# Cross attention and a routed FFN: four parts of 16 batches, scatters between the two halves of O, moved side work, and gates on pairs of gathered rows

**Profile.** One profiled execution on the slowest core, in us unless ns is written; L12 is line 12 of the kernel. 1 busy time (PEld: TensorE's weight loads), 2 busy tenths in 40 slices (PEclk: granted clock), 3 DMA queues, 4 the chain that ended last, 5 costly groups with the idle time before them and its releaser, 6 DMA issues. The chain is left out here.

```text
span 1056.0 us, 28889 instructions
## 1 busy us (share of the span) xinstructions
PE 956.4 (91%) x9838; PEld 799.0 (76%) x9838; DVE 836.7 (79%) x1903; ACT 646.9 (61%) x1354; POOL 749.9 (71%) x1122
## 2 busy tenths in 40 slices
PE   7899999999999999999999999987799979999960
PEld 6677777878787887877878878776698848997750
DVE  5898989989998999998999899898465425655761
ACT  4776779878777777766777877765244324444310
POOL 5345456667778778667777877877655387688887
PEclk9999999999999999999999999998899979999995
DMA  9164223252433333233244332354256545568531
GB/s 271 43 198 76 47 53 63 47 156 57 81 60 75 65 68 73 57 64 76 57 89 90 64 76 58 82 142 84 73 169 186 142 125 158 151 168 171 144 119 60
DMA packets 222733, 106.55 MB, mean 101 GB/s; under 512 B 160464, under 2 KB 214384, under 8 KB 221456
## 3 DMA queue, kind: packets, MB, share of 16 engines
q1 hardware_dynamic: 214400, 87.91, 35.6%
q0 software_dynamic: 8192, 16.79, 5.9%
HBM read 38.59 MB, written 34.60 MB: 69 GB/s over the span
## 5 line engine op out<-in xcount | busy, mean ns | idle before, releaser
L536 POOL TENSOR_TENSOR O_lo<-O,O_hi 128x512 f16<-128x512 f32 x128 | 145.7, 1158 | 160.8 <-ACT O_hi L706 160.8
L1034 DVE TENSOR_TENSOR pt_lo<-Q,pt_hi 77x512 f16<-77x512 f32 x256 | 163.9, 679 | 37.7 <-ACT pt_hi L698 37.0
L483 POOL DMA_INDIRECT xs<-x2cat,pos x128 | 133.3, 1042 | 47.7 <-issue 45.2
L592 POOL DMA_INDIRECT ctx_raw<-ys,pos_y x128 | 130.0, 1015 | 46.6 <-issue 20.5
L698 ACT ACTIVATE pt_hi<-Q 77x512 f16<-77x512 f32 x256 | 144.5, 590 | 27.2 <-PE Q L1281 26.7
L674 ACT ACTIVATE v_hi<-W,sc 77x512 f16<-77x512 f32 x128 | 87.8, 687 | 116.9 <-PE W L1147 112.3
L1281 PE MATMUL Q<-ident,P 128*77 128x128 f32 x1024 | 147.0, 277 | 1.5 <-ACT P L681 0.8
L1213 PE MATMUL S<-G,xTm 128*128 128x462 f32 (+1 forms) x384 | 143.2, 508 | 0.0
L1268 PE MATMUL S<-v_hi,pt_hi 96*128 96x65 f16 x1024 | 110.6, 197 | 29.6 <-DVE P L1003 26.5
L1268 PEld LDWEIGHTS S<-v_hi,pt_hi 96*128 96x128 f16 x1024 | 94.4, 97 | 50.2 <-DVE P L1003 45.2
L1281 PEld LDWEIGHTS Q<-ident,P 128*77 128x77 f32 x1024 | 121.1, 148 | 2.6 <-issue 1.5
(11 more groups left out here) (256 smaller groups left out, 2909.2 us busy)
## 6 DMA issues: line engine op xcount, KB each, us to landing
ys<-ysb SPq DMA_DIRECT2D x44, 256.0 KB
xg_early<-xs SPq DMA_DIRECT2D x60, 128.0 KB
xp<-x2cat SPq DMA_DIRECT2D x64, 64.0 KB, 1.9
y_out<-X SPq DMA_DIRECT2D x16, 256.0 KB
xg_late<-xs SPq DMA_DIRECT2D x28, 128.0 KB
xs<-zero_in SPq DMA_DIRECT2D x24, 128.0 KB, 2.5
X<-x_in SPq DMA_DIRECT2D x1, 2240.0 KB, 8.3
xs<-x2cat,pos POOLq DMA_INDIRECT x128, 2.3
```

The lines of the kernel that those rows point to most:

```text
L483: pool.indirect_dma_start(out=xs_d[batch_part(b)][:, :], out_offset=index(pos, b, k), in_=x2cat[:, b % RING, :], in_offset=None).then_inc( ...
L536: pool.tensor_tensor(O_lo[:, half_], O[:, (t + 1) % 2, half_], O_hi[:, half_], ALU.subtract).then_inc(s["p_Olo"], 1)
L592: pool.indirect_dma_start(out=Yr[:, u % YR, i * D:(i + 1) * D], out_offset=None, in_=ys_d[batch_part(b)][:, :], in_offset=index(pos_y, b, ...
L1034: dve.tensor_tensor(pt_lo[0:NK, j % 2, c * 512:(c + 1) * 512], QB[q_bank(j, c)][0:NK, :], pt_hi[0:NK, j % 2, c * 512:(c + 1) * 512], ALU.s ...
```

**Starting point.**

| | before |
|---|---|
| time, median of 3 | 1058.4 us (1058.39 to 1060.32) |
| profiled execution | 1057.89 us, span 1056.0 us |
| TensorE busy | 956.4 us (91%) |
| VectorE busy | 836.7 us (79%) |
| GpSimd busy | 749.9 us (71%) |
| ScalarE busy | 646.9 us (61%) |
| TensorE busy in 50 us, 100 to 700 us | 47.1 to 49.4 us |
| TensorE busy in the last 56 us | 20.4 us |

**Reference program.**

```python
def attn(query, context):                       # 16 heads of 64
    q = query @ w_q; k, v = split(context @ w_kv)
    attn = softmax(q k^T * SCALE)               # per head, 128 x 77
    return (attn @ v) @ w_out + b_out
def ffn(x2):                                    # 8 experts, 128 -> 176 -> 128, the best 2 for each row
    logits = x2 @ router_w.T; the gate of a chosen expert is its logit
    for e in range(8):
        out += gate[:, e] * ((silu(x2 @ w1[e].T) * (x2 @ w3[e].T)) @ w2[e].T)
    return out + (silu(x2 @ sw1.T) * (x2 @ sw3.T)) @ sw2.T     # shared expert
x = x + attn(layernorm(x), ctx)
x = x + ffn(layernorm(x))
```

**Patch.**

- The parts are 16, 16, 16, 16 batches; each has 12 routed steps, 48 in all. The pieces of a part's tables are put in slots whose number modulo 8 is 1 to 4, and into any slot after 64.
- GpSimd issues a slot's two scatters after the first half of O_hi is there and ahead of both O_lo halves.
- The subtraction that makes `cg_lo` moves from VectorE to GpSimd. VectorE's tables and weight maxima come ahead of the last two pieces of `pt_lo` rather than behind them.
- x is loaded in 15 pieces of 3 or 4 batches in place of two large ones; the zeros of a part are written in a slot of its own.
- A gate product takes two gathered row sets (256 columns) behind every second gather. VectorE's adds are placed 1.5 steps apart in place of 1.65.

```diff
+XQ = list(range(XP[2], XP[3], 3)) + list(range(XP[3], NB, 4)) + [NB]
+X_AT = [4 + k for k in range(6)] + [16, 17] + [19 + k for k in range(7)]
...
-PART = [24, 24, 16]
+PART = [16, 16, 16, 16]
...
-        TAIL = max(NB + S_SCATTER, TAB_SLOT[-1] + TAB_PIECES)
+        TAB_AT = []
+        for first in TAB_SLOT:
+            first = max(first, TAB_AT[-1][-1] + 1 if TAB_AT else 0)
+            TAB_AT.append([t for t in range(first, NB + 6 * CB) if t % CB in (1, 2, 3, 4) or t > NB][:TAB_PIECES])
+        TAIL = max(NB + S_SCATTER, TAB_AT[-1][-1] + 1)
...
-        SET_PACE, SET_AGE = 1.65, 5
+        SET_PACE, SET_AGE = 1.5, 5
...
+            def load_x(k):
+                lo, hi = XQ[k], XQ[k + 1]
+                sp.wait_ge(s["amax_f_done"], 3)
...
+                sp.dma_start(X[:, lo:hi, :], x_d[:, lo:hi, :]).then_inc(s[f"ld_x{2 + k % 2}"], 16)
...
-                    i = t - TAB_SLOT[p] - TAB_PIECES + 2
+                    i = t - TAB_AT[p][8] - 2
...
+            def context_low(t):
+                pool.wait_ge(s["a_cg"], (t + 8) // GB)
+                pool.tensor_tensor(cg_lo[:, :], ctx_raw[:, (t + 4) * NK:(t + 4 + GB) * NK], cg_hi[:, :].bitcast(F),
+                                   ALU.subtract).then_inc(s["p_cg"], 1)
...
                 if on(t, 1, NB + 1):
+                    pool.wait_ge(s["a_Ohi"], 2 * (t - 1) + 1)
+                scatters(t)
+                if on(t, 1, NB + 1):
                     O_low(t)
-                scatters(t)
+                if on(t + 1, 0, NB - GB) and t % GB == GB - 1:
+                    context_low(t + 1)
...
-                rows = Yr[:, u % YR, i * D:(i + 1) * D]
-                pool.tensor_tensor(rows, rows, best[:, b // CB, col:col + 1].broadcast_to([128, D]),
-                                   ALU.mult).then_inc(s["p_gate"], 1)
+                rows = Yr[:, u % YR, i * D:(i + 2) * D].rearrange("p (i n) -> p i n", n=D)
+                gates = best[:, b // CB, col:col + 2].unsqueeze(2).broadcast_to([128, 2, D])
+                pool.tensor_tensor(rows, rows, gates, ALU.mult).then_inc(s["p_gate"], 1)
...
-                    if u >= GATE_AGE:
-                        gate_row(u - GATE_AGE, i)
+                    if u >= GATE_AGE and i % 2 == 1:
+                        gate_rows(u - GATE_AGE, i - 1)
...
-                if on(t + 1, FIRST, NB - GB) and j == GB - 1:
-                    context_low(t + 1)
-                if on(t, 0, NB):
-                    pt_low(2); pt_low(3)
...
                 for p in range(NP):
-                    if on(t - TAB_SLOT[p], 0, TAB_PIECES):
-                        tables(p, t - TAB_SLOT[p])
+                    if t in TAB_AT[p]:
+                        tables(p, TAB_AT[p].index(t))
+                if on(t, 0, NB):
+                    pt_low(2); pt_low(3)
```

More of the change, by code:

```diff
@@ L59 @@
 S_CHOOSE, S_PLACE, S_SCATTER = CB + 5, CB + 9, CB + 11
-S_AMAX, S_W13 = 8, 11
+S_AMAX, S_W13 = 9, 12
 def program(nc, x_d, ctx_d, wq_d, wk_d, wv_d, wo_d, bo_d, rw_d, w1_d, w3_d, w2_d,
@@ L195, in program @@
         names = ("ld_x0 ld_x1 ld_x2 ld_x3 ld_ctx0 ld_ctx1 ld_ctx2 ld_qk0 ld_qk1 ld_wv ld_wo ld_w1 ld_w3 ld_id "
-                 "ld_w2e ld_w2 ld_kc ld_hc zs zx0 zx1 zx2 st_out "
+                 "ld_w2e ld_w2 ld_kc ld_hc zs zx0 zx1 zx2 zx3 st_out "
                  "amax_zero amax_done amax_all m_turn m_low m_wide m_pow scale_step wv_lo_done "
@@ L203, in program @@
                  "p_ve p_rstd p_xb p_xln p_x2f p_x2lo p_lg p_M p_pos p_step p_Olo "
-                 "d_pick p_base p_gate "
+                 "d_pick p_base p_gate p_cg "
                  "f_T e_T f_C f_A f_B f_y e_hC e_hA e_X e_add g_sC g_sA g_y "
@@ L234, in x_bank, with x_loaded @@
             return QB[(5 * t + 2) % 2] if t < NB else QB[1]
+        def x_loaded(eng, b):
+            k = max([k for k in range(len(X_AT)) if XQ[k] <= b], default=None)
+            if k is None:
+                eng.wait_ge(s["ld_x0" if b < XP[1] else "ld_x1"], 16)
+            else:
+                eng.wait_ge(s[f"ld_x{2 + k % 2}"], 16 * (k // 2 + 1))
         SOONER = 2
@@ L342, in store_rows @@
                 sp.dma_start(xp_d[b * NQ:(b + 1) * NQ, :], x2cat[:, b % RING, :]).then_inc(s[f"xp{b % 4}"], 16)
+            def load_x(k):
+                lo, hi = XQ[k], XQ[k + 1]
+                sp.wait_ge(s["amax_f_done"], 3)
+                if lo >= XP[3]:
+                    sp.wait_ge(s["wo_lo_done"], 1)
+                if lo >= XP[3] + H * DH // D:
+                    sp.wait_ge(s["w13_lo_done"], 4)
+                if k >= 2:
+                    sp.wait_ge(s[f"ld_x{2 + k % 2}"], 16 * (k // 2))
+                sp.dma_start(X[:, lo:hi, :], x_d[:, lo:hi, :]).then_inc(s[f"ld_x{2 + k % 2}"], 16)
             EDGE_SLOTS = 4
@@ L399, in _ @@
             for t in range(1, LAST + 1):
[L400 to L408, removed]
+                if t in (10, 12, 14, 16)[:NP]:
+                    sp.dma_start(xs_d[(t - 10) // 2][E * CAP:E * CAP + E * GRAN, :], zero_d).then_inc(s["zs"], 16)
                 if on(t, 1, NB + 1):
@@ L412, in _ @@
                     store_rows(t - 4)
+                if t in X_AT:
+                    load_x(X_AT.index(t))
                 clear_edges(t)
@@ L526, in logits_out @@
                 pool.tensor_copy(lgc[:, b // CB % 2, b % CB, :], xTm[:, (t + 1) % 2, T_LG:T_RK]).then_inc(s["p_lg"], 1)
-            def x_loaded(eng, b):
-                eng.wait_ge(s[f"ld_x{max(k for k in range(4) if XP[k] <= b)}"], 16)
             def O_low(t):
@@ L593, in gather, with gate_rows @@
                                         in_offset=index(pos_y, b, k)).then_inc(s[f"ga{u % YR}"], 16)
-            def gate_row(u, i):
+            def gate_rows(u, i):
                 b, k = u // 2 * GB + i, u % 2
@@ L787, in _, with first_context_low @@
         def _(dve):
[L788 to L791, removed]
+            def first_context_low():
+                dve.wait_ge(s["a_cg"], 1)
+                dve.tensor_tensor(cg_lo[:, :], ctx_raw[:, 0:GB * NK], cg_hi[:, :].bitcast(F), ALU.subtract).then_inc(s["d_cg"], 1)
             def largest_of(k):
@@ L809, in _ @@
                 if q == 1:
-                    context_low(FIRST)
+                    first_context_low()
                 if q == 2:
@@ L879, in moments @@
                 if one:
-                    dve.wait_ge(s[f"ld_x{max(k for k in range(4) if XP[k] <= t + 2)}"], 16)
+                    x_loaded(dve, t + 2)
                     last = dve.bn_stats(bn[:, 0, :], X[:, t + 2, :])
@@ L948, in tables @@
                     dve.wait_ge(s["p_pos"], c + 1)
+                    wait(dve, "d_posy", p)
                     step(dve.tensor_tensor(cnt, base[:, c + 1, :], k[:, K_CAP:K_CAP + E], ALU.subtract))
@@ L1035, in pt_low @@
                                       pt_hi[0:NK, j % 2, c * 512:(c + 1) * 512], ALU.subtract).then_inc(s["d_PTlo"], 1)
-                if on(t, 3, NB + 3):
+                if on(t, 3, LAST):
                     residual(t - 1)
@@ L1048, in slot @@
                     pt_low(0); pt_low(1)
-                if on(t, -2, NB + 3):
+                if on(t, -2, LAST + 1):
                     moments(t)
@@ L1055, in slot @@
                     powers(1)
-                if on(t + 1, FIRST, NB - GB) and j == GB - 1:
-                    context_low(t + 1)
-                if on(t, 0, NB):
-                    pt_low(2); pt_low(3)
                 if t == 0:
-                    ffn_largest(0); ffn_largest(1)
+                    ffn_largest(0)
                 if t == 1:
@@ L1066, in slot @@
                 if on(t, 2, S_AMAX + 1):
-                    ffn_largest(t)
+                    ffn_largest(t - 1)
                 if t == S_AMAX + 1:
@@ L1114, in add_gathered @@
                     wait(dve, "e_X", ORDER.index(q) + 1)
-                wait(dve, "p_gate", GB * (u + 1))
+                wait(dve, "p_gate", GB // 2 * (u + 1))
                 wait(dve, "e_add", u)
                 dve.tensor_tensor(X4(q), X4(q), Yr[:, u % YR, :], ALU.add).then_inc(s["e_add"], 1)
+            residual(LAST - 1)
             turned(0)
@@ L1122, in _ @@
                     turned(n + 1)
+                if n == 1:
+                    moments(LAST + 1)
                 if on(n - LAG - 1, NR, NI):
@@ L1132, in _ @@
                     slot(LAST + n)
+                if n == 0:
+                    residual(LAST)
         @block.tensor
@@ L1231, in g_piece @@
                     if k == 0:
-                        wait(pe, "d_cg", (t + 8) // GB)
+                        pe.wait_ge(s["d_cg"], 1)
+                        wait(pe, "p_cg", t // GB + 1)
                         wait(pe, "d_res", t - 2)
```

**Predicted.** Both engines were to set the end: GpSimd at 1044 less 3 us, TensorE at 1020.01 plus 17 and some 4, each 1041. With 2 us back from the attention stage and 2 us above the span: 1041 us, between 1029 and 1053.

**After the run.** Slower: a run takes 1.1% more time than it did.

The changed kernel takes 1072.8 us (median of 10 runs, 1065.24 to 1078.61) against 1060.6 us for the kernel before in the same comparison: a ratio of 1.0114, 95% interval 1.0083 to 1.0144. It is 1.1% slower. Its profiled execution took 1076.42 us, with a span of 1074.5 us.

What follows compares the result with a forecast made beforehand.

Steps and rivals of the forecast that it cites:

- The last part's gathers no longer set the end: 32 in place of 80: End of kernel, GpSimd: four parts leave 32 gathers (50 us) behind the last part, not 80 (126 us).
- Four more routed steps of 4.2 us, 17 us: Second stage, TensorE: padding makes 48 routed steps of 44, at 4.2 us each, 17 us more work.
- TensorE's last matmul 17 us later, at 1037 us: End through TensorE: last matmul, before at 1020.01, starts 17 us later; add and store, some 4 us, give 1041.
- The product on pairs saves about 3 us in 16 pairs: Last part's gathers, GpSimd: one gate product over two row sets saves a little of two 0.41 us starts, about 3 us.
- The earlier parts keep up, 50 us of gathers against 50 us of steps: Parts before the last: GpSimd's gathers, 50 us a part, keep up with 50 us of routed steps each.
- The first stage returns only 2 us: Attention stage, TensorE 94 to 99% busy: moved subtraction, side work, earlier scatters and split x loads return 2 us.
- The strongest way to the other side, GpSimd late by 0.4 us in each slot of the first stage: Scatters and context subtraction delay GpSimd in 64 slots, 26 us, eating the gain: 1067 us; chance of slower 0.11.

**Why the prediction was wrong.**

The main cause of the measured outcome is the pace of the gathers. The product on pairs of row sets let GpSimd issue a gather every 1.52 us in place of 1.57, and beside those gathers TensorE's completion signals came some 3 us behind the recorded ends of its matmuls (median, in the second and third part's gathers), so that routed steps took mostly 5 to 8 us in place of 4.2. Late time, by which the routed steps exceed 4.2 us each, grew from 27.1 to 68.9 us. With single products put back, and nothing else, the kernel took 1042.8 us (0.988 of the kernel before) where the changed one took 1072.8 (1.0114); with the products on pairs kept and a 2-column instruction that slows the pace to 1.62 us, it took 0.9864 of the kernel before.

Point by point:

- *The last part's gathers no longer set the end: 32 in place of 80.* Right. In the changed kernel the chain ends with TensorE's last matmul at 1068 us and three adds, and GpSimd's last gather starts at 1065.8 us.
- *Four more routed steps of 4.2 us, 17 us.* Right as a count, and 4.2 us is what most steps take that have no gathers beside them (four of the 14 that began ahead of the first gather took 5.5 to 8.2 us).
- *TensorE's last matmul 17 us later, at 1037 us.* This is the step that failed: it took the price of a routed step from an undisturbed stretch and used it for all 48 steps, whatever GpSimd does beside them. Measured was 1068.2 us. Of the 41.8 us by which late time grew, 28.1 lie beside the second and third part's gathers (2.1 us before, 30.2 after) and 9.9 beside the first part's. The warning was in the trace of before: steps there took up to 17.4 us between 834 and 880 us, when the first gathers ran, with 19.5 us of late time; the prediction gave it no price.
- *The product on pairs saves about 3 us in 16 pairs.* A pair took 3.04 us in place of 3.14, which is 1.6 us in 16 pairs; and the sign was wrong for the whole: a GpSimd that is 0.05 us a gather faster cost some 30 us.
- *The earlier parts keep up, 50 us of gathers against 50 us of steps.* Not so in the changed kernel: GpSimd had pauses of 29, 17 and 17 us between the parts' gathers (start of one gather to the next), because the steps it waited for were late. With single products put back the pauses were 15, 3 and 3 us, so there it nearly held.
- *The first stage returns only 2 us.* Mis-sized: it returned 10.8 us. With four parts put alone into the kernel before, the first stage was 12.0 us longer, so the other edits together gained 22.8 us; which of them is open.
- *The strongest way to the other side, GpSimd late by 0.4 us in each slot of the first stage.* It did not come: that stage ended 10.8 us earlier, and the loss was in the second.

That single products give 1042.8 us, near the 1041 us predicted, is partly two errors that meet: the first stage gained 11.8 us there and late time still cost 7.4 us more than before.

**What to carry to other kernels.**

A faster engine off the critical path can slow the one on it, as the product on pairs did here: before a saving on a side engine is booked, look at what its instructions issue, and at what pace. Price a step from the stretch in which the neighbour's work runs, and look for stretches of the old trace in which the same step was already slower. When waits have no releaser in the profile, compare the recorded end of the instruction with the start of the one that waits for it: the difference is time that no busy share shows.

**What the runs showed of the hardware.**

- Gathers by GpSimd's indirect DMA, 128 rows of 512 bytes each, hold up TensorE's completion signals beside routed steps when they come every 1.52 us or faster. After the first part's gathers, late time was 30.2 and 44.4 us at 1.52 and 1.46 us a gather, and 2.1 to 9.4 us at 1.57 us and slower. Pace alone does not make it: at 1.52 us a gather the shared expert's steps had no late signals (median lag 0.01 us), at 1.46 us they had (1.5 us). What it is in a routed step that makes it the more sensitive, no run shows.
- The first part's gathers begin with eight that have no products between them, and were slow at every pace up to 1.62 us (16 to 38 us of late time), for up to 50 us; with an instruction between those eight too, and 1.73 us a gather, it was 3.3 us. That this head starts a slow state that outlasts it is argued, not shown: that run changed the pace of all of the gathers as well.
- The mean load of the DMA engines does not explain it: they were busy 48% in a slow stretch (128 GB/s) and 62% (175 GB/s) in an undisturbed one, both at a granted clock of 1.00. Where the late steps were longest the clock fell after they had begun: to an average of 0.74 beside the first part's gathers of the changed kernel, and of 0.84 in the later ones at 1.46 us a gather. There the clock adds to the loss; in the changed kernel's second and third part's gathers (30.2 us, clock 1.00) it has no share.
- A lead, no more: beside the second and third part's gathers of the changed kernel, 34 of the 67 TensorE signals that lag over 0.6 us come within 0.15 us of the end of a gate product on GpSimd, where an even spread over a pair's 3.04 us would give about 7. At 1.46 us a gather, with products of 64 columns, it is 9 of 50, about what an even spread would give.
- The Trainium skill, "Trainium Architecture — The Big Picture", section "What this means for kernel authors", holds that in SBUF only VectorE and GpSimd contend for a port, and that engines and DMA cannot contend there. By that these gathers would not touch TensorE through SBUF. The runs show that they delay its signals; they don't show where, so they neither bear the page out nor contradict it.
